# A scan step's eight 128-column matmuls made as sixteen 64-column ones

## The chip, the cores and the metric

The kernel runs on one core of a Trainium2 chip. A core has a matrix engine (TensorE, PE in the rows; its loads of the stationary matrix have a track of their own, PEld), a vector engine (VectorE, DVE), a scalar engine (ScalarE, ACT), GpSimd (POOL) and a queue for transfers (SyncE, SP). They run side by side and wait for one another through semaphores. The metric is the time of one execution on the chip in microseconds (us); less is better.

TensorE multiplies a stationary matrix, which is loaded first (LDWEIGHTS, up to 128 rows by 128 columns), with a moving one that streams past it (MATMUL). The columns of the stationary matrix become the output's partitions in PSUM.

## The reference

The model is a state-space mixer (128 heads of 64, in 8 groups that share B and C), a routed LoRA layer, a causal attention and a second LoRA layer, with a layer norm behind each. Only the mixer's product inside a chunk of 128 tokens matters here:

```python
xch = (hs * dt[..., None]).reshape(b, nc, CHUNK, H, P)
A_cum = jnp.cumsum(A_dt, axis=-1)
L = jnp.exp(_segsum(A_dt))
Y_diag = jnp.einsum('bzlhn,bzshn,bhzls,bzshp->bzlhp', Cc, Bc, L, xch)
...
Y_off = jnp.einsum('bzlhn,bzhpn,bhzl->bzlhp', Cc, prev, jnp.exp(A_cum))
Y = (Y_diag + Y_off).reshape(b, s, H, P) + hs * D[None, None, :, None]
```

`Y_diag` is, for each head, a 128x128 matrix (C times B, times the decay L, masked to the lower triangle) times `dt*x` of that head, 128 tokens by 64.

## The kernel before

The layers run one behind the other: `prologue` (to about 140 us), `scan` (the mixer, to 2077 us), `router_layer`, `attention`, `lora_layer`, `last_norm`. Each engine has its own program in each layer, written out by hand.

**The scan's tiling.** `scan` loops over 8 groups of 16 heads (the first one written out, seven in a loop). A group has 16 steps (`STEPS`): a step is one chunk of 128 tokens for one half of the group's heads, 8 heads. There are 4 chunks to a sequence (`NZ`), and z is the chunk's number within it (0 to 3). So there are 8 x 16 = 128 steps, 32 for each z.

**A step on TensorE** has these parts, each with its line: "hturn" (L533) transposes the step's x; "decay" (L539), twice, makes the exponents `lb` of four heads, from bfloat16 parts with 15 rows; ScalarE and VectorE make the masked matrices `M` of four heads from it (L642, L644, L714). "scan" is first, where z > 0, `ya` from the carried state (L548), then eight products `yd`, one for each head (L555): the stationary matrix is `M` of the head, 128x128 float32, the moving one is `xdt` (dt*x) of the head, 128x64 float32. Where z < 3 a product with `Btok` follows (L561), the new state. "turn" transposes the gated y (L567), and "project" multiplies it with the output weights (L73 to L75 on `ob`). Between these stand the next tiles' projections (L73 to L75 on `pj`, float32 values in a rounded form, "r", three products for each).

**The order** is a list, `scan_order()`, that all engines follow; "scan" of a step stands late in the step behind it. On TensorE the eight products have `ya` (z > 0) or the transposes L567 (z = 0) ahead of them, and L561 (z < 3) or other work (z = 3) behind.

**Who waits.** The last `yd` product raises `yd_ready`. VectorE then adds `yd` to `yb` (L729), from which GpSimd goes on (L790, L793). L561 writes the PSUM bank `ya`, which L548 has written before and VectorE must first have read (L725, `hst`); the wait is for `ya_read`. A float32 matmul shows as two loads and two matmuls in the trace (two passes); one on "r" values or a transpose shows as one of each.

Of the kernel before, what the change touches and what calls it, by code (L numbers as in the profile page):

```python
# [17 lines left out]
P = 128  # L18
# [5 lines left out]
H, HP, NG = 128, 64, 8  # L24
# [17 lines left out]
def after(eng, sem, it, per, n, unit=1):  # L42


    value = (it * per + (n + 1)) * unit
    if not isinstance(value, int) or value > 0:
        eng.wait_ge(sem, value)
# [21 lines left out]
def split3(pe, out, pairs, first=True, last=True):  # L69

    n = len(pairs)
    for i, ((sh, sl), (mh, ml)) in enumerate(pairs):
        pe.matmul(out, sh, mh, start=first and i == 0, stop=False)  # L73
        pe.matmul(out, sh, ml, start=False, stop=False)  # L74
        done = pe.matmul(out, sl, mh, start=False, stop=last and i == n - 1)  # L75
    return done
# [219 lines left out]
def scan(nc, K, D):  # L296
    with ExitStack() as st:
# [17 lines left out]
        xdt = [S.sb(f"xdt{i}", [P, HH, HP]) for i in range(2)]  # L315
# [4 lines left out]
        M = [S.sb(f"M{i}", [P, 4, P]) for i in range(4)]  # L320
# [8 lines left out]
        yd, ya = S.ps("yd"), S.ps("ya")  # L329
# [16 lines left out]
        def pj_wait(eng, sems, g, use, back=0):  # L346


            n = PROJ_USES.index(use)
            after(eng, sems[n % 2], g, NPU // 2, n // 2 - back)  # L350

        def groups(eng, stages, only=None):

            def run(g, order):
                for what, i in order:
                    if i >= 0:
                        stages(g, what, i)
                    elif not (isinstance(g, int) and g == 0):
                        stages(g - 1, what, i + STEPS)
            run(0, ORDER)  # L360
            with eng.Fori(1, NG) as g:
                run(g, ORDER)
            run(NG, [x for x in ORDER if x[1] < 0])

        def bank_of(use):
            return pj[PROJ_USES.index(use) % 2]

        def pj_sem(what, i, sems=None):
            return (sems or pj_ready)[PROJ_USES.index((what, i)) % 2]
# [10 lines left out]
        def tile_of(s):  # L380
            return s % NT
# [112 lines left out]
        @block.tensor  # L494
        def _(pe):
            def xs(t):
                return lambda k: (K.xh[:, k, t], K.xl[:, k, t])

            def stages(g, what, i):
                if what == "tile":  # L500
                    q, kind, j = TILES[i]
                    piece = {"B": 0, "C": 1, "hs": 2 + j // 2 + (6 if q >= 2 else 0)}[kind]
                    after(pe, w_ready, g, NPC, piece)
                    pj_wait(pe, pj_read, g, ("tile", i), 1)
                    w, c = (whs, j) if kind == "hs" else (wbc, int(kind == "C"))
                    x = xs(slice((q % 2) * SEQ, (q % 2 + 1) * SEQ))
                    split3(pe, bank_of(("tile", i))[:, :], [((w["h"][:, k, c * P:(c + 1) * P], w["l"][:, k, c * P:(c + 1) * P]), x(k))
                                                          for k in range(KD)]).then_inc(pj_sem("tile", i), 1)
                elif what == "gate":
                    after(pe, w_ready, g, NPC, 5 if i < 8 else 11)  # L510
                    pj_wait(pe, pj_read, g, ("gate", i), 1)
                    x = xs(slice(tile_of(i) * P, (tile_of(i) + 1) * P))
                    split3(pe, bank_of(("gate", i))[:, :], [(x(k), (wg["h"][:, k, :], wg["l"][:, k, :])) for k in range(KD)]
                           ).then_inc(pj_sem("gate", i), 1)
                elif what == "bturn":
                    after(pe, silu_ready, g, len(TILES), 6 * i)
                    after(pe, tb_read, g, NTU, TURN_USES.index((what, i)) - 1)
                    for z in range(NZ - 1):
                        done = pe.transpose(tb[:, z * P:(z + 1) * P], BT[:, i, z * P:(z + 1) * P], K.ident[:, :])
                    done.then_inc(tb_ready, 1)  # L520
                elif what == "cb":
                    after(pe, silu_ready, g, len(TILES), 6 * i + 1)
                    after(pe, tb_read, g, NTU, TURN_USES.index((what, i)) - 1)
                    for z in range(NZ):
                        c = slice(z * P, (z + 1) * P)
                        done = pe.matmul(tb[:, c], BT[:, i, c], CTr[:, i, c], start=True, stop=True)
                    done.then_inc(tb_ready, 1)
                elif what == "hturn":
                    after(pe, silu_ready, g, len(TILES), LAST_TILE[i // NZ])
                    after(pe, tb_read, g, NTU, TURN_USES.index((what, i)) - 1)  # L530
                    z = i % NZ
                    for j in range(CT):
                        done = pe.transpose(tb[:, j * P:(j + 1) * P], hs[:, j, z * P:(z + 1) * P], K.ident[:, :])  # L533
                    done.then_inc(tb_ready, 1)
                elif what == "decay":
                    s, a = divmod(i, 2)
                    after(pe, row_full[s % 2], g, STEPS // 2, s // 2, 64)
                    after(pe, e_relu, g, 2 * STEPS, i - 1)
                    pe.matmul(lb[:, :], nrow[s % 2][:, a, :], srow[s % 2][:, a, :, :].rearrange("r j l -> r (j l)"),  # L539
                              start=True, stop=True).then_inc(lb_ready, 1)  # L540
                elif what == "scan":
                    q, z = divmod(i, NZ)
                    b = q % 2
                    chunk = slice(z * P, (z + 1) * P)
                    if z > 0:

                        after(pe, ya_read, g, NOU, OFF_USES.index(("off", i)) - 1)
                        pe.matmul(ya[:, :], CTr[:, b, chunk], flat(prev[:, :, :]), start=True, stop=True).then_inc(ya_ready, 1)  # L548
                    after(pe, y0_ready, g, STEPS, i - 1)
                    after(pe, xdt_ready, g, STEPS, i)  # L550
                    for a in range(2):
                        after(pe, m_ready, g, 2 * STEPS, 2 * i + a)
                        for j in range(4):
                            h = 4 * a + j
                            done = pe.matmul(yd[:, h * HP:(h + 1) * HP], M[(2 * i + a) % 4][:, j, :], xdt[i % 2][:, h, :],  # L555
                                             start=True, stop=True)
                    done.then_inc(yd_ready, 1)
                    if z < NZ - 1:
                        after(pe, ya_read, g, NOU, OFF_USES.index(("state", i)) - 1)
                        after(pe, xdec_ready, g, len(STATES), STATES.index(i))  # L560
                        pe.matmul(ya[:, :], Btok[:, b, z, :], flat(xdec[:, :, :]), start=True, stop=True).then_inc(ya_ready, 1)  # L561
                elif what == "turn":
                    after(pe, gated, g, STEPS, i)
                    after(pe, gb_read, g, STEPS, i - 1)
                    y = flat(yb[i % 4][:, :, :])
                    for j in range(CT):
                        done = pe.transpose(gb[:, j * P:(j + 1) * P], y[:, j * P:(j + 1) * P], K.ident[:, :])  # L567
                    done.then_inc(gb_ready, 1)
                elif what == "project":
                    after(pe, w_ready, g, NPC, 7 if i < 8 else 13)  # L570
                    after(pe, gb_read, g, STEPS, i)
                    after(pe, ob_read, g, STEPS, i - 1)
                    split3(pe, ob[:, :], [((gh[i % 2][:, j, :], gl[i % 2][:, j, :]), (wo["h"][:, j, :], wo["l"][:, j, :]))
                                          for j in range(CT)]).then_inc(ob_ready, 1)
            groups(pe, stages)

        @block.scalar
# [907 lines left out]
```

## Time and profile before

| | us |
|---|---|
| median of 3 runs | 3545.38 |
| lowest and highest run | 3544.24 and 3548.56 |
| span of the profiled execution | 3520.1 |
| the rest around the span, against the median | 25.3 |
| of the span: prologue and first loads | 140 |
| of the span: the scan | 1937 |
| of the span: the other layers | 1443 |

TensorE is busy for 89% of the span, VectorE for 60%, ScalarE for 52%, GpSimd for 21%. The span is that of one execution, taken from its first to its last instruction; a run's time holds 25 us more.

### The profile page before, as it was taken

The numbers are of one execution on the slowest core, as the hardware profiler recorded it, in microseconds if no ns is written. First come the engines' busy times: TensorE is split into PE (matmuls) and PEld (weight loads), VectorE is DVE, ScalarE is ACT, GpSimd is POOL, SyncE is SP. The second block draws the span as 40 slices with busy tenths as digits, with TensorE's granted clock in tenths as the row PEclk, the third lists the DMA queues.
The fourth block names the chain that finished last, engine by engine and source line by source line (L and its number), as shares of the span: only waits on it lengthen the run. The fifth ranks groups of instructions, "written<-read, shape, count | busy, mean of one in ns | idle before, by whom it ended". The sixth has DMA issues, their size and how long they took to land. (4 is left out here: it accounts for less than half of the span.)

```text
span 3520.1 us, 49248 instructions
## 1 busy us (share of the span) xinstructions
PE 3123.1 (89%) x14984; PEld 2412.1 (69%) x14984; DVE 2098.5 (60%) x3321; ACT 1842.3 (52%) x3172; POOL 730.8 (21%) x794
## 2 busy tenths in 40 slices
PE   3799999998998998999998977989899898988976
PEld 2576776676776776767766756767777676777764
DVE  4466776676667666666666764545554554555444
ACT  1576685676776675766866741433343333334321
POOL 0224333233333233243242342000000000000002
PEclk8799999999999999999999986999999999999997
DMA  2110011001001001101110000110101001010000
GB/s 82 60 37 17 31 38 34 27 26 46 24 18 46 27 21 40 38 11 38 38 34 27 26 22 24 36 37 13 42 18 36 24 24 36 12 48 12 24 19 33
DMA packets 58940, 109.33 MB, mean 31 GB/s; under 512 B 25584, under 2 KB 31600, under 8 KB 58736
## 3 DMA queue, kind: packets, MB, share of 16 engines
q1 hardware_dynamic: 58736, 106.78, 9.3%
q8 instruction: 107, 1.75, 0.2%
q14 instruction: 97, 0.79, 0.1%
HBM read 100.92 MB, written 5.83 MB: 30 GB/s over the span
## 5 line engine op out<-in xcount | busy, mean ns | idle before, releaser
L692 DVE SCALAR_TENSOR_TENSOR conv<-pj,cw,conv 128x511 f32<-128x511 f32 (+2 forms) x384 | 286.4, 748 | 131.4 <-ACT conv L600 122.3
L714 DVE TENSOR_TENSOR M<-M,cbm 128x512 f32<-128x512 f32 x256 | 203.6, 795 | 250.4 <-ACT M L644 248.3
L778 POOL TENSOR_TENSOR yb<-hst,cf 128x512 f32<-128x512 f32 x128 | 169.2, 1322 | 722.9 <-ACT hst L636 722.9
L1241 ACT ACTIVATE probs<-a_s,nmax 128x128 f32<-128x128 f32 (+3 forms) x256 | 134.4, 527 | 283.1 <-DVE nmax L1275 283.1
L555 PEld LDWEIGHTS yd<-xdt,M 128*128 128x128 f32 x2048 | 247.8, 193 | 46.4 <-issue 46.4
L849 POOL MEMSET norm_eps<- 128x1 f32 x4 | 0.4, 98 | 1279.5 <-POOLq L1060 1235.6
L555 PE MATMUL yd<-xdt,M 128*128 128x64 f32 x2048 | 244.3, 273 | 0.0
L600 ACT ACTIVATE conv<-pj,cb,cw 128x512 f32<-128x512 f32 x128 | 99.6, 778 | 258.7 <-PE pj L75 247.9
L73 PE MATMUL ob<-wo_h,gh 128*128 128x512 f32 x512 | 213.9, 418 | 20.8 <-DVE wo_l L677 18.1
L73 PE MATMUL pj<-xh,whs_h 128*128 128x512 f32 x512 | 216.6, 423 | 15.3 <-DVE conv L692 13.6
L73 PE MATMUL pj<-wg_h,xh 128*128 128x512 f32 x512 | 217.6, 425 | 0.0
L793 POOL TENSOR_TENSOR yb<-yb,sgate 128x512 f32<-128x512 f32 x128 | 188.7, 1475 | 97.0 <-DVE yb L729 86.6
L644 ACT ACT_TABLE_LOAD x160 | 205.3, 1283 | 2.8
L790 POOL TENSOR_TENSOR yb<-yb,hst 128x512 f32<-128x512 f32 x96 | 123.8, 1289 | 385.4 <-DVE yb L729 385.4
L74 PE MATMUL pj<-wg_l,xh 128*128 128x512 f32 x512 | 203.7, 398 | 0.0
L75 PE MATMUL pj<-wg_h,xl 128*128 128x512 f32 x512 | 202.5, 396 | 0.0
L75 PE MATMUL ob<-wo_h,gl 128*128 128x512 f32 x512 | 202.5, 395 | 0.0
L74 PE MATMUL ob<-wo_l,gh 128*128 128x512 f32 x512 | 202.0, 394 | 0.0
L75 PE MATMUL pj<-xh,whs_l 128*128 128x512 f32 x512 | 202.0, 394 | 0.0
L74 PE MATMUL pj<-xl,whs_h 128*128 128x512 f32 x512 | 200.7, 392 | 0.0
L706 DVE TENSOR_TENSOR xdt<-hst,cf 128x512 f32<-128x512 f32 x128 | 138.6, 1083 | 82.7 <-ACT hst L636 80.7
L642 ACT ACTIVATE M<-lb 128x512 f32<-128x512 f32 x256 | 152.3, 595 | 55.7 <-PE lb L539 55.7
(276 smaller groups left out, 8384.1 us busy)
## 6 DMA issues: line engine op xcount, KB each, us to landing
raw<-in_scan_pieces SPq DMA_DIRECT2D x96, 512.0 KB, 4.2
araw<-in_attention_pieces SPq DMA_DIRECT2D x64, 512.0 KB, 3.3
nrow<-scratch_n_row SPq DMA_DIRECT2D x384, 2.0 KB
raw<-in_bc_pieces SPq DMA_DIRECT2D x16, 256.0 KB, 2.7
scratch_coef<-coef SPq DMA_DIRECT2D x1, 2112.0 KB, 9.6
cf<-scratch_coef SPq DMA_DIRECT2D x16, 132.0 KB, 2.6
x_raw<-in_xT SPq DMA_DIRECT2D x1, 2048.0 KB, 9.3
acc<-in_x SPq DMA_DIRECT2D x1, 2048.0 KB, 14.7
```

Source lines behind the costliest of these rows:

```text
L73: pe.matmul(out, sh, mh, start=first and i == 0, stop=False)
L74: pe.matmul(out, sh, ml, start=False, stop=False)
L75: done = pe.matmul(out, sl, mh, start=False, stop=last and i == n - 1)
L555: done = pe.matmul(yd[:, h * HP:(h + 1) * HP], M[(2 * i + a) % 4][:, j, :], xdt[i % 2][:, h, :], start=True, stop=True)
L642: act.activation(e, lb[:, :], ACT.Relu).then_inc(e_relu, 1)
L644: act.activation(e, e, ACT.Exp, scale=-1.0).then_inc(e_ready, 1)
L692: dve.scalar_tensor_tensor(conv[i % 2][:, shift:], bank_of((what, i))[:, 0:SEQ - shift], w[:, 3 - shift:4 - shift], conv[i % 2][:, shift:] ...
L706: dve.tensor_tensor(xdt[i % 2][:, :, :], hst[i % 2][:, :, :], coef(half, DT, tile_of(i)), ALU.mult).then_inc(xdt_ready, 1)
L714: dve.tensor_tensor(M[i % 4][:, :, :], M[i % 4][:, :, :], cbm[:, (s // NZ) % 2, s % NZ, :].unsqueeze(1).broadcast_to([P, 4, P]), ALU.mult) ...
L778: pool.tensor_tensor(yb[i % 4][:, :, :], hst[i % 2][:, :, :], coef(half, SKIP, 0), ALU.mult).then_inc(hsd_ready, 1)
L793: pool.tensor_tensor(flat(yb[i % 4][:, :, :]), flat(yb[i % 4][:, :, :]), sgate[i % 4][:, :], ALU.mult).then_inc(gated, 1)
L1241: act.activation(probs[i % 4][:, 0:width], sb_[i % 2][:, 0:width], ACT.Exp, bias=nmax[:, i:i + 1], accum_out=rsum[:, i:i + 1]).then_inc(s_ ...
```

## The change

Each of the eight products of a step is written as two, the first with columns 0 to 63 of the head's `M` as the stationary matrix and PSUM partitions 0 to 63 as the output, the second with columns 64 to 127 and partitions 64 to 127. The moving matrix is the same 128x64 both times. The semaphore is raised once, by the last of the sixteen. Nothing else changes: the order of all other instructions on every engine, the tiles and the transfers are the same. The values computed are the same too.

```diff
@@ -552,8 +552,9 @@
                         after(pe, m_ready, g, 2 * STEPS, 2 * i + a)
                         for j in range(4):
                             h = 4 * a + j
-                            done = pe.matmul(yd[:, h * HP:(h + 1) * HP], M[(2 * i + a) % 4][:, j, :], xdt[i % 2][:, h, :],
-                                             start=True, stop=True)
+                            for rows in (slice(0, HP), slice(HP, P)):
+                                done = pe.matmul(yd[rows, h * HP:(h + 1) * HP], M[(2 * i + a) % 4][:, j, rows], xdt[i % 2][:, h, :],
+                                                 start=True, stop=True)
                     done.then_inc(yd_ready, 1)
```

With it the lines behind L555 move down by one: the products are L556 in the changed kernel, L561 becomes L562, L567 becomes L568, L729 becomes L730.

## Rows read from the trace of the kernel before

**Rows 1.** The page: span, busy time of each engine, TensorE and its clock in 40 slices

```profile
span 3520.1 us, 49248 instructions
...
PE 3123.1 (89%) x14984; PEld 2412.1 (69%) x14984; DVE 2098.5 (60%) x3321; ACT 1842.3 (52%) x3172; POOL 730.8 (21%) x794
...
PE   3799999998998998999998977989899898988976
...
PEclk8799999999999999999999986999999999999997
```

**Rows 2.** Stretches: window, length, PE busy, granted clock, DMA share, GB/s

```profile
140.00:2077.00 1937.00, 1817.23 (x8729) 0.98 0.09 29
```

**Rows 3.** What TensorE waited for in the scan: us in total, times, longest

```profile
PE lb L539 <- ACT M L642: 33.5, 39, 3.4
PE pj L73 <- DVE wbc_l L681: 25.6, 7, 4.2
PE ya L561 <- DVE hst L725: 23.4, 24, 1.7
PE ob L73 <- DVE wo_l L677: 18.1, 14, 2.2
```

**Rows 4.** Line 555: duration of one in ns (min/median/max), first and last start

```profile
L555 PEld LDWEIGHTS yd<-xdt,M x2048: 187/192/333, 140.4 to 2075.0; 128*128 128x128 f32 x187
L555 PE MATMUL yd<-xdt,M x2048: 217/275/475, 140.4 to 2075.0; 128*128 128x64 f32 x187
```

**Rows 5.** Timeline of a z = 3 step: start, length (us), engine, line, count

```profile
1031.47 1.02 PE L548 MATMUL ya<-prev,CT 128*128 128x512 f32 x2
...
1031.90 0.19 PEld L555 LDWEIGHTS yd<-xdt,M 128*128 128x128 f32 x1 [0.24 <-issue]
1032.33 1.89 PE L555 MATMUL yd<-xdt,M 128*128 128x64 f32 x16
1032.33 1.75 PEld L555 LDWEIGHTS yd<-xdt,M 128*128 128x128 f32 x15 [0.24 <-issue]
...
1034.00 0.19 PEld L73 LDWEIGHTS pj<-xh,whs_h 128*128 128x128 f32 x1
...
1034.11 0.19 PEld L74 LDWEIGHTS pj<-xl,whs_h 128*128 128x128 f32 x1
```

**Rows 6.** Timeline of a z = 1 step, matmuls and loads

```profile
1009.47 0.60 PE L567 MATMUL gb<-ident,yb 128*128 128x128 f32 x4
1009.90 1.02 PE L548 MATMUL ya<-prev,CT 128*128 128x512 f32 x2
1010.76 1.89 PE L555 MATMUL yd<-xdt,M 128*128 128x64 f32 x16
...
1012.54 0.30 PEld L561 LDWEIGHTS ya<-xdec,Btok 128*128 128x128 f32 x2
```

**Rows 7.** Timeline of a z = 0 step, loads and the first product

```profile
999.73 1.86 PEld L555 LDWEIGHTS yd<-xdt,M 128*128 128x128 f32 x16
1001.51 0.30 PEld L561 LDWEIGHTS ya<-xdec,Btok 128*128 128x128 f32 x2
...
999.84 1.90 PE L555 MATMUL yd<-xdt,M 128*128 128x64 f32 x16
```

**Rows 8.** Timeline around the 15-row product L539, matmuls, then loads

```profile
1005.74 0.60 PE L533 MATMUL tb<-ident,hs 128*128 128x128 f32 x4
1006.27 0.38 PE L539 MATMUL lb<-srow,nrow 15*128 15x512 bf16 x1
...
1006.26 0.09 PEld L539 LDWEIGHTS lb<-srow,nrow 15*128 15x128 bf16 x1 [0.17 <-issue]
1006.58 0.19 PEld L73 LDWEIGHTS ob<-wo_h,gh 128*128 128x128 f32 x1 [0.23 <-issue]
1006.69 0.19 PEld L74 LDWEIGHTS ob<-wo_l,gh 128*128 128x128 f32 x1
```

**Rows 9.** Timeline in the attention: a bfloat16 product with all 128 rows

```profile
2602.32 0.33 PE L1169 MATMUL a_s<-k_h,q_h 128*128 128x256 f32 x1
...
2602.49 0.10 PEld L1170 LDWEIGHTS a_s<-maskb,identb 128*128 128x128 bf16 x1
```

**Rows 10.** Line 729: what VectorE's addition waited for

```profile
  PE yd L555: 16.8, 41
```

## The prediction

> **What bounds the kernel now.** First the page: TensorE is busy for 89% of the span and in the scan's slices nearly all the time, at the upper of its clock's two levels [rows 1]. The stretch of the scan says it closer: 1817 of 1937 us busy, granted clock 0.98 [rows 2]; what is left is waits of some tens of us in all [rows 3]. So in the scan time on TensorE is time of the kernel, unless a wait right behind takes it in. VectorE hardly waits for `yd` (16.8 us in 41 of 128 steps [rows 10]), so when `yd` comes matters less than how long TensorE is taken by it.
>
> Then the eight products themselves. There are 16 passes, each a load and a matmul [rows 4]. In the z = 3 step a load starts when the matmul ahead of it starts to stream: the fifteen later loads begin at 1032.33 and the last of them ends 1.75 later, so it begins at 1032.33 + 1.75 - 0.19 = 1033.89, and (1033.89 - 1032.33) / 14 = 0.111 us lies between two. L73's load is at 1034.00 and L73 streams when the next load starts, at 1034.11. The group takes 1034.11 - 1032.33 = 1.78 us = 16 x 0.111 [rows 5]. What sets the 0.111? Not the streaming of 64 columns: L548 streams 512 float32 columns twice in 1010.76 - 1009.90 = 0.86 us, 0.84 ns a column, so 64 columns take 0.054 [rows 6]. A load of 128 columns that nothing hides costs 1006.69 - 1006.58 = 0.11 us [rows 8], 0.86 ns a column. So **the loads set the pace**: each takes 0.111 us and the matmul beside it uses half of that. And nothing is lost at the group's ends where no wait comes in: its first load, at 1031.90, lies under L548's second pass, and L73's load under the last pass [rows 5].
>
> **The change part by part.**
>
> Pace. The passes become 32, each with a load of 64 columns and a matmul of 64 columns. The trace has no load of fewer than 128 columns. Since a load goes by the column at the speed of streamed data (0.86 against 0.84 ns above), half a load should take 0.056, and streaming takes 0.054, so a pass is 0.056 and 32 of them are 1.79: **the same as before, no gain and no loss**. The bounds: 0.111 a pass if a half load costs a whole one (that is 1.78 us a step more), and, below, half of 0.056 a pass on average if the two halves run side by side (0.89 less). I take 0.056, as the rows on both kinds of streaming give it. For the size of a load the Trainium skill's page "TensorE: Matmul & The Clock Gate", section "LDWEIGHTS (loading the stationary operand)", says that its time goes by the columns, not the rows; nothing here shows it yet.
>
> The group's ends. The halves use one part of the array's columns at a time, and every other product uses them all. The nearest row for such a change of shape is L539, which uses 15 rows of the array. The four transposes ahead of it stream from 1005.74 on for 0.43 us (so long do four take in rows 6: 1009.90 - 1009.47), to 1006.17; the record of 0.60 is 0.17 longer than that, the way through the array. L539's load starts only at 1006.26: 0.09 after the streaming ended, where a load otherwise starts before it ended. On the way out, L539's record ends at 1006.65, its streaming 0.17 before, at 1006.48, and L73's load starts at 1006.58: 0.10 later, and then the whole load of 0.11 is uncovered [rows 8]. A change of type alone doesn't do that: L1169's record ends at 2602.65, so its streaming at 2602.48, and the bfloat16 load with all 128 rows starts at 2602.49 [rows 9]. I take it that **a change of the array's shape empties it: 0.09 us and an uncovered load each way**. On this the Trainium skill's page "TensorEngine Tiling (Array Packing)", section "Key Properties", says that a change of the tiling mode drains the engine; the rows of L539 agree, and without it the ends would cost nothing.
>
> The sum of a step. After: 0.09 + 0.056 (first half load, uncovered) + 31 x 0.056 + 0.054 (last streaming) + 0.09 + 0.11 (the next load, uncovered) = 2.14 us. Before 1.78, in the z = 3 step and the z = 0 step alike (999.84 to the second load of L561, 1001.51 + 0.11 = 1001.62 [rows 7]). That is **0.36 us more**. In the z = 1 step the group takes 1012.65 - 1010.76 = 1.89 before, since L561's load had not been let go until 1012.54 [rows 6]: 0.25 more.
>
> How many of each. 32 steps with z = 0 and 32 with z = 3 pay 0.36: 23 us. Of the 64 with z = 1 or 2, 24 have L561 waiting for VectorE's `hst` for 23.4 us, about 1 us each [rows 3]; there the longer group only shortens the wait: nothing. The other 40 are between the two cases, 0.25 to 0.36, say 0.3: 12 us. Together 35 us. Of what remains, TensorE's other waits (33.5 us for `M` in 39 places, 18.1 for `wo_l` in 14 [rows 3]) may take in a little; VectorE and GpSimd go on from `yd` themselves and come later as well, so I take off only 2. The prologue, the other layers and the transfers are untouched. So 33 us on the profiled execution's 3520.1 us, or on the median, 25.3 above it: 3545.4 + 33 = **3578 us**. With the bounds of this case (ends costing 0.04 to 0.13 us each way, a pass 0.054 to 0.058) it is 3558 to 3600.
>
> **The rivals.**
>
> 1. The halves run side by side (faster). They use different columns of the array and different partitions of PSUM, so nothing they touch is shared but the moving data. For it: the loads set the pace and the array's own streaming is half idle. Against it: a load starts in the trace when the matmul ahead of it has begun to stream, never earlier; for a second half to go along with the first, its load would have to pass a matmul that still waits. If it holds, 16 pairs take 16 x 0.056 = 0.89, and with the ends 0.35 more, 1.24 against 1.78: 0.54 less. 64 steps give 35 us; in those with z = 1 or 2 `hst` lets L561 go at about 1012.54 whatever `yd` does, so I count 5 there: 3505 us, or 3478 if the ends cost nothing. The same page on tiling says in that section that different tiles can load and multiply in parallel; by that it would be this time.
>
> 2. A half is not prefetched across the change of position (much slower). The mechanism: the first load of each half waits until the other half has stopped streaming, 15 times a step, so 15 x 0.054 = 0.8 us more with the load uncovered; it decides as soon as the loads of the two positions cannot be open at once. Some of it goes into the 23.4 us of waits: 128 x (0.36 + 0.8) less about 20 is 130 us, 3675 us. If the array empties at each change too, 15 x 0.09 more, it is 3840. For it: L539's rows show that a change of shape isn't prefetched; against it: the halves have the same shape and differ only in place. The Trainium skill's page "TensorE: Matmul & The Clock Gate", section "The mechanism", says that a load overlaps running matmuls only where the row group differs; here loads overlap matmuls of the same 128 rows all along [rows 5], and so I give it little.
>
> 3. A half load costs a whole one, or a load and a matmul can't be issued faster than the closest row shows, 0.108 us for a pair (the four transposes). Then 32 x 0.11 = 3.5 us, 1.8 more beside the ends: 128 x 2.1 less 23 is 250 us, 3795 us.
>
> 4. The ends cost nothing: using part of the array's columns, unlike part of its rows, empties nothing and leaves the loads covered, and 32 x 0.056 is 16 x 0.111: 3545 to 3549 us.
>
> **How the numbers follow.** The forecast's case 0.44, side by side 0.23, not prefetched 0.13 (most of it at 3675), a whole load 0.10, no cost 0.10. A range of 3490 to 3695 holds the first and the last, most of rival 1 and the cheaper form of rival 2, about eight in ten; the forecast's own range is 3558 to 3600. A change of about 0.2%, 7 us, is what a measurement of this kernel can tell. Faster by more is rival 1 alone, 0.23; within 0.2% is rival 4 and the edge of the forecast's case, 0.10; slower is the rest, 0.67.
>
> **What would show it.** In the changed kernel's line for the products: 4096 loads and matmuls. In the timeline of a z = 3 step: 32 passes, with about 1.75 us from the first matmul's start to the last's (0.89 for rival 1, 2.6 or more for rivals 2 and 3). The first load would start about 0.09 us after L548's last streaming, not under it, and L73's load 0.09 after the last product's, with the next load 0.11 behind. The wait of L561 for `hst` would fall from 23.4 us. The scan would be about 33 us longer and every other layer the same. The forecast is wrong if the passes keep any other distance than 0.056, since 32 x 128 of them make 10 ns worth 41 us, or if the loads at the ends are still covered.

## The result and the profile after

| | before | changed | ratio, 95% interval |
|---|---|---|---|
| first comparison, median us | 3546.66 | 3507.52 (3498.49 to 3519.92) | 0.990 (0.988 to 0.993) |
| second comparison | 3541.77 | 3509.23 (3504.30 to 3516.38) | 0.991 (0.990 to 0.993) |

The changed kernel is faster by 0.9%, some 32 to 39 us. The forecast was 3578 us, slower; the measured time is close to that of rival 1 (3505 us), which stood at 0.23.

The page of the changed kernel, the lines that answer to [rows 1]:

```profile
span 3508.3 us, 53344 instructions
...
PE 3064.9 (87%) x17032; PEld 2309.5 (66%) x17032; DVE 2096.4 (60%) x3321; ACT 1841.2 (52%) x3172; POOL 725.4 (21%) x794
```

There are 2048 more loads and 2048 more matmuls, and TensorE is busy for 58 us less. The line of the products (duration of one in ns, min/median/max) and a step with z = 3 from its timeline, as in [rows 4, 5]:

```profile
L556 PEld LDWEIGHTS yd<-xdt,M x4096: 132/138/227, 139.6 to 2061.9; 128*64 128x64 f32 x196
L556 PE MATMUL yd<-xdt,M x4096: 222/222/369, 139.6 to 2062.0; 128*64 128x64 f32 x196
...
1026.24 1.02 PE L548 MATMUL ya<-prev,CT 128*128 128x512 f32 x2
1027.20 1.15 PE L556 MATMUL yd<-xdt,M 128*64 128x64 f32 x32
...
1028.28 0.19 PEld L73 LDWEIGHTS pj<-xh,whs_h 128*128 128x128 f32 x1
1028.39 0.19 PEld L74 LDWEIGHTS pj<-xl,whs_h 128*128 128x128 f32 x1
```

A group's 32 matmuls take 1.15 us with the last one's whole record, so the last starts 1.15 - 0.22 = 0.93 after the first. That is 16 x 0.058 us for 32 matmuls, two in each 0.058. L548's second pass has streamed at 1026.24 + 0.86 = 1027.10; the first half load stands with the first matmul, at 1027.20, 0.10 later and not under L548 as in [rows 5]; L73 streams when the load behind it starts, at 1028.39. The products take 1028.39 - 1027.10 = **1.29 us, where it was 1.78**.

What TensorE waits for in the scan, next to [rows 3] (us in total, times, longest):

```profile
PE ya L562 <- DVE hst L726: 63.9, 62, 2.4
PE lb L539 <- ACT M L643: 35.4, 54, 1.4
PE pj L73 <- DVE wbc_l L682: 25.8, 7, 4.2
PE ob L73 <- DVE wo_l L678: 13.3, 12, 1.1
```

The wait for `hst` has grown from 23.4 us in 24 steps to 63.9 us in 62. A z = 1 step's timeline, next to [rows 6], shows why:

```profile
1004.75 1.02 PE L548 MATMUL ya<-prev,CT 128*128 128x512 f32 x2
...
1005.70 1.15 PE L556 MATMUL yd<-xdt,M 128*64 128x64 f32 x32
...
1006.10 0.69 DVE L745 TENSOR_TENSOR gl<-gb,gh 128x512 fp32r<-128x512 f32 x1 [0.28 <-ACT gh L649]
...
1006.71 0.68 DVE L726 TENSOR_TENSOR hst<-ya,cf 128x512 f32<-128x512 f32 x1
...
1007.51 0.30 PEld L562 LDWEIGHTS ya<-xdec,Btok 128*128 128x128 f32 x2 [0.80 <-issue]
```

`yd` is through at 1005.70 + 1.15 = 1006.85, but VectorE makes `gl` first, and `hst` reads `ya` until 1007.39; L562 can start at 1007.51. From L548 to that load it is 2.76 us; before it was 1012.54 - 1009.90 = 2.64 [rows 6]. In these steps the shorter products bring nothing. In every step that waits here, `gl` runs on VectorE right ahead of `hst`.

### The profile page after: what moved, and what is told of

The parts are those of the page before. It is cut to its first block and busy times, and to the rows that moved or that the text cites. A ratio compares the mean times of both kernels' runs of the same rounds, so it can differ in the third digit from the quotient of the medians.

```text
span 3508.3 us, 53344 instructions
## 1 busy us (share of the span) xinstructions
PE 3064.9 (87%) x17032; PEld 2309.5 (66%) x17032; DVE 2096.4 (60%) x3321; ACT 1841.2 (52%) x3172; POOL 725.4 (21%) x794
## 5 line engine op out<-in xcount | busy, mean ns | idle before, releaser
L779 POOL TENSOR_TENSOR yb<-hst,cf 128x512 f32<-128x512 f32 x128 | 159.2, 1244 | 728.8 <-ACT hst L637 728.8
L73 PE MATMUL pj<-xh,whs_h 128*128 128x512 f32 x512 | 216.8, 423 | 17.7 <-DVE conv L693 16.2
L73 PE MATMUL ob<-wo_h,gh 128*128 128x512 f32 x512 | 213.3, 417 | 16.0 <-DVE wo_l L678 13.3
L73 PE MATMUL pj<-wg_h,xh 128*128 128x512 f32 x512 | 221.6, 433 | 0.0
L556 PEld LDWEIGHTS yd<-xdt,M 128*64 128x64 f32 x4096 | 130.5, 138 | 78.4 <-issue 67.8
L562 PE MATMUL ya<-xdec,Btok 128*128 128x512 f32 x192 | 112.8, 671 | 64.2 <-DVE hst L726 63.9
```

What stands on the lines that cost most here:

```text
L556: done = pe.matmul(yd[rows, h * HP:(h + 1) * HP], M[(2 * i + a) % 4][:, j, rows], xdt[i % 2][:, h, :], start=True, stop=True)
L779: pool.tensor_tensor(yb[i % 4][:, :, :], hst[i % 2][:, :, :], coef(half, SKIP, 0), ALU.mult).then_inc(hsd_ready, 1)
```

## The experiments

**A second profile of both kernels.** The profiled execution of before had a span 25 us under the median of its runs. Was that the profile's doing?

> The kernel before once more, for a second profile of it. Its profiled execution had a span of 3520 us where the timed runs have a median of 3547 us; the changed kernel's runs are 1.9 us above their spans. If the first profile was merely a short execution, this one has a span nearer 3543 us and the scan's groups take about 250 us each. If a profile always shortens it, the span is 3520 us again.

Its span is 3530.5 us with a run of 3532.24 us, and all its runs are about 2 us above their spans. So the first one was a short execution, and the 25 us that the table of before calls "the rest around the span" are mostly the difference between one execution and another. The time goes with TensorE's clock: in 25 runs of the kernel before the mean granted clock goes from 0.949 (3551.5 us) to 0.958 (3526.5 us), and a line through all of them has 2.5 us for each 0.001. The first profile's execution had 0.959. This is needed below.

> The changed kernel once more, for a tighter ratio. Theory (two positions open at once): a load waits only for its own half of the columns, matmuls start in program order, so the last pass of one half and the first pass of the next run together; 17 slots of 0.058 us, 0.93 us from the first to the last start in each step, as in its first profile. Time 3500 to 3515 us. If the first result was a matter of the chip, the time is within 0.2% of the kernel before.

3509.23 us, ratio 0.991 (0.990 to 0.993).

**The halves apart.** A position is, from here on, the half of the array's columns that a product uses, with the half of the PSUM partitions that it writes. Is it the neighbour at the other position or the narrow product that gains? Here all first halves of four heads come first:

```diff
-for j in range(4):
-    h = 4 * a + j
-    for rows in (slice(0, HP), slice(HP, P)):
+for rows in (slice(0, HP), slice(HP, P)):
+    for j in range(4):
+        h = 4 * a + j
```

> Same products of 64 columns, but in each four heads all first halves come ahead of all second halves. Two positions open, matmuls in order: only 3 neighbours of 32 passes differ in position, 29 slots of 0.058 us, 1.64 us from the first to the last start; with the emptied array at both ends that is the blind forecast's step (2.1 us in all), 3570 to 3580 us. Rival (a pass of half the width is simply shorter, whatever stands beside it): 0.93 us from first to last start and 3507 us.

```profile
1022.31 1.02 PE L548 MATMUL ya<-prev,CT 128*128 128x512 f32 x2
...
1023.27 1.54 PE L556 MATMUL yd<-xdt,M 128*64 128x64 f32 x32
...
1024.85 0.19 PEld L74 LDWEIGHTS pj<-xl,whs_h 128*128 128x128 f32 x1
```

From the first to the last start it is 1.54 - 0.22 = 1.32 us, neither 1.64 nor 0.93; the step takes 1024.85 - 1023.17 = 1.68 us. The time is 3512.51 us, ratio 0.992 (0.990 to 0.995). Both theories miss the step. The time is within the noise of the second one's 3507 us, which is luck, as its step of 0.93 us is not there.

**The halves in twos.** The order within four heads is now first halves of two heads, second halves of the two, and again:

```diff
-for j in range(4):
-    h = 4 * a + j
-    for rows in (slice(0, HP), slice(HP, P)):
+for j, lo in ((0, 0), (1, 0), (0, HP), (1, HP), (2, 0), (3, 0), (2, HP), (3, HP)):
+    h, rows = 4 * a + j, slice(lo, lo + HP)
```

> Same products of 64 columns, in the order first halves of two heads, second halves of the same two, and so on. Two positions open, matmuls in order: 7 neighbours differ in position, 25 slots of 0.058 us, 1.40 us from first to last start, and a time between the two, 3535 to 3550 us. If loads and matmuls could pass one another freely between the two positions, as many would run together as in the changed kernel: 0.93 us and 3507 us; if a pass is simply shorter, the same.

```profile
1021.57 1.02 PE L548 MATMUL ya<-prev,CT 128*128 128x512 f32 x2
...
1022.53 1.20 PE L555 MATMUL yd<-xdt,M 128*64 128x64 f32 x32
...
1023.76 0.19 PEld L74 LDWEIGHTS pj<-xl,whs_h 128*128 128x128 f32 x1
```

First to last start 0.98 us, the step 1.33 us, time 3506.65 us, ratio 0.990 (0.988 to 0.992): nearly as good as alternating. The theory's 1.40 us and 3535 to 3550 us did not come. So the two positions run together although four passes of one stand ahead of four of the other.

**One position.** The same 16 narrow products, all written to partitions 0 to 63, so that every pass is at the same place of the array. The second halves overwrite the first ones, so the output is not the model's; the first step of all keeps whole products:

```diff
-done = pe.matmul(yd[rows, h * HP:(h + 1) * HP], M[(2 * i + a) % 4][:, j, rows], xdt[i % 2][:, h, :],
+done = pe.matmul(yd[0:HP, h * HP:(h + 1) * HP], M[(2 * i + a) % 4][:, j, rows], xdt[i % 2][:, h, :],
```

> Every product of 64 columns writes partitions 0 to 63, so the second halves land on the first ones (the output is not the reference's; only the first step of all keeps whole products). Same number, size and order of loads and matmuls as the changed kernel, but all at one position of the array. If the gain comes from the two positions running side by side: passes 0.058 us apart, 1.81 us from first to last start, the array emptied at both ends, some 33 us over the kernel before, 3570 to 3580 us. If narrower products or smaller loads gain by themselves: 0.93 us and 3507 us.

```profile
1042.17 1.02 PE L548 MATMUL ya<-prev,CT 128*128 128x512 f32 x2
1043.13 2.08 PE L560 MATMUL yd<-xdt,M 128*64 128x64 f32 x32
...
1043.12 1.94 PEld L560 LDWEIGHTS yd<-xdt,M 128*64 128x64 f32 x32 [0.76 <-issue]
...
1045.24 0.19 PEld L74 LDWEIGHTS pj<-xl,whs_h 128*128 128x128 f32 x1
...
PE ya L566 <- DVE hst L730: 8.4, 8, 1.4
```

First to last start 2.08 - 0.22 = 1.86 us (1.81 expected); the first record holds its own load, so the pace is better read from the loads: the last starts at 1043.12 + 1.94 - 0.14 = 1044.92, and 31 distances in 1.80 us are 0.058 each, as expected. The step takes 1045.24 - 1043.03 = 2.21 us. The gain is gone, so it comes from the two positions side by side, not from narrower products. (Neighbours also write the same output here. Where they don't, in the halves apart, the first passes go at the same pace; see the windows below.) The time is 3545.55 us, ratio 1.001 (1.000 to 1.003), not the 3570 to 3580 expected: the step that the forecast had described, yet 5 us more and not 33.

What goes on when the halves are apart can be read by counting the `yd` matmuls under way in short windows: window, length, busy (count), clock, DMA. First the halves apart, from the group's start, then one position likewise:

```profile
1023.26:1023.54 0.28, 0.27 (x4) 1.00 0.00 0
1023.54:1023.84 0.30, 0.30 (x12) 1.00 0.00 0
1023.84:1024.10 0.26, 0.26 (x13) 1.00 0.00 0
```

```profile
1043.12:1043.40 0.28, 0.27 (x4) 1.00 0.00 0
1043.40:1043.70 0.30, 0.30 (x8) 1.00 0.00 0
1043.70:1043.98 0.28, 0.28 (x8) 1.00 0.00 0
```

For 0.28 us, while the first position has its first passes, both go alike; from then on the kernel with the halves apart has 12 and 13 under way, one position 8 and 8. Eight passes of the first position stand ahead; one position alone would need 8 x 0.058 = 0.47 us for them. So the second position's matmuls begin while some of the first position's still wait: three, by the single records, in which the second position starts at 1023.555 and the last three passes of the first at 1023.608, 1023.662 and 1023.720. The passes that then run together belong to different heads (the first position's third and fourth, the second's first) and stream different `xdt`, so the gain doesn't need the two to share their moving matrix.

**Quarters.** If two positions run together, do four?

```diff
-for rows in (slice(0, HP), slice(HP, P)):
-    done = pe.matmul(...)
+for lo in range(0, P, 32):
+    rows = slice(lo, lo + 32)
+    done = pe.matmul(...)
```

> Each head in four products of 32 columns, at four positions. The halves put apart showed that a matmul at one position may start ahead of earlier ones that wait at the other, some four passes ahead. If that holds for four positions, four passes run together and a pass is as long as its 64 streamed columns, 0.054 to 0.058 us: 16 slots, about 0.9 us from first to last start, and 3500 to 3515 us. If no more than two run together: 32 slots, 1.8 us, 3570 us. If instructions can't be issued that fast (16 in 0.11 us), something between.

```profile
1031.70 1.02 PE L548 MATMUL ya<-prev,CT 128*128 128x512 f32 x2
1032.66 1.10 PE L557 MATMUL yd<-xdt,M 128*32 128x64 f32 x64
...
1033.79 0.19 PEld L74 LDWEIGHTS pj<-xl,whs_h 128*128 128x128 f32 x1
...
PE ya L563 <- DVE hst L727: 67.2, 63, 2.5
```

64 passes start within 1.10 - 0.22 = 0.88 us, four together, 16 such groups, every 0.88 / 15 = 0.059 us at most; if a load of 32 columns takes half of one of 64 (an estimate), the 64 streamed columns (0.054, by [rows 6]) set the pace now. Issuing keeps up: 128 instructions in 0.94 us of load records. The step takes 1033.79 - 1032.56 = 1.23 us, 0.06 less than with halves. But the time is 3526.88 us, ratio 0.995 (0.993 to 0.997), more than with halves and outside the 3500 to 3515 expected, with a mean clock of 0.947 in its runs against 0.9535.

**What the ends cost.** Only the last head, or only the last four, in halves:

```diff
-for rows in (slice(0, HP), slice(HP, P)):
+for rows in (slice(0, HP), slice(HP, P)) if h == 7 else (slice(0, P),):   # last head
+for rows in (slice(0, HP), slice(HP, P)) if a == 1 else (slice(0, P),):   # last four
```

> Seven heads of a step as whole products, only the last in two halves. Theory (the array is emptied for 0.09 us, with an uncovered load, at each change of shape, however few halves stand between): a step takes 14 x 0.111 + 0.09 + 0.056 + 3 x 0.058 + 0.09 + 0.11 = 2.07 us where nothing waits, 0.29 more than before; time 3540 to 3555 us, since part of it goes into the wait for hst. Rival (the cost of the ends grows with the number of halves): the step stays near 1.8 us and the time at 3540 us or below.

> Four heads of a step whole, the last four in halves. Same theory: 8 x 0.111 + 0.09 + 0.056 + 9 x 0.058 + 0.09 + 0.11 = 1.76 us, what four heads gain side by side being just what the two changes of shape cost; time within 0.3% of the kernel before, 3530 to 3545 us. If the time followed the number of halved heads alone, it would lie midway to the changed kernel, about 3524 us.

The last head's:

```profile
1039.78 1.02 PE L548 MATMUL ya<-prev,CT 128*128 128x512 f32 x2
1040.64 1.93 PE L556 MATMUL yd<-xdt,M 128*128 128x64 f32 x18
...
1042.61 0.19 PEld L74 LDWEIGHTS pj<-xl,whs_h 128*128 128x128 f32 x1
```

The last four's:

```profile
1026.38 1.02 PE L548 MATMUL ya<-prev,CT 128*128 128x512 f32 x2
1027.24 1.61 PE L556 MATMUL yd<-xdt,M 128*128 128x64 f32 x24
...
1028.89 0.19 PEld L74 LDWEIGHTS pj<-xl,whs_h 128*128 128x128 f32 x1
...
PE ya L562 <- DVE hst L726: 36.3, 45, 2.0
```

The steps take 1042.61 - 1040.64 = 1.97 us and 1028.89 - 1027.24 = 1.65 us, each 0.1 under the sum expected. Two terms of about 0.06 were too much in it: behind a whole product, whose pass is 0.111 us with only 0.054 of streaming, a part of the emptying falls into time that was idle anyway; and the halves take one turn of 0.058 less, as both positions start together. One halved head costs 0.19 us a step, so the cost lies in the ends and not in the number of halves. The times are 3541.74 us, ratio 1.000 (0.999 to 1.002), and 3510.47 us, ratio 0.992 (0.989 to 0.994). The second missed its range of 3530 to 3545 us by 20: with only 0.13 us off the step it does nearly as well as the whole change.

**hst ahead of gl.** On VectorE, in the steps z = 1 and 2, the read of `ya` (L725) goes ahead of the `gl` (L744) of the step before it; z = 3 stays as it was:

```diff
 elif what == "turn":
+    if (i + 1) % NZ in (1, 2):
+        from_start(g, i + 1)      # the waits and the tensor_tensor of hst, moved from "scan"
     after(dve, gh_ready, g, STEPS, i)
```

> The kernel before, with VectorE's hst (L725) of the steps z = 1 and 2 ahead of gl (L744) of the step behind, so that it reads ya 0.6 us or more earlier. Theory (hst holds L561 in a few steps only): the wait of 22 us goes to under 5, and the time falls by 10 to 20 us, 3522 to 3532 us against 3542. Rival (gl's users wait instead, ob and gb): no change.

> The changed kernel with hst of the steps z = 1 and 2 ahead of gl. Theory (shorter products run into the wait of L562 for hst, 64 us in 62 steps, which eats more than half of what they save there): the wait falls below 25 us and the time by 25 to 45 us, to 3465 to 3485 us. Rival (the scan is held by another chain of ScalarE and VectorE at 245.6 us a group): the wait goes elsewhere and the time stays at 3507 us.

Without the halves it brings 3532.73 us, ratio 0.999 (0.997 to 1.001): the wait falls from 22.0 to 11.2 us, that for `wo_l` rises from 20.4 to 36.4, and no gain is certain (10 to 20 us were expected). With the halves it is 3494.03 us, ratio 0.988 (0.986 to 0.990), 15 us under the changed kernel, where 25 to 45 were expected. The wait, changed kernel with `hst` first:

```profile
PE ya L562 <- DVE hst L677: 34.1, 31, 1.8
PE ob L73 <- DVE wo_l L686: 24.9, 11, 2.4
```

Half of the 63.9 us is gone, in half of the steps. In 23 of the 31 left VectorE is still at the sums `acc` of the output when `hst` could run; one of them:

```profile
560.49 1.45 DVE L757 SCALAR_TENSOR_TENSOR acc<-gacc,rms,acc 128x512 f32<-128x512 f32 x1 [0.18 <-POOL rms L809]
561.87 0.68 DVE L677 TENSOR_TENSOR hst<-ya,cf 128x512 f32<-128x512 f32 x1
...
562.68 1.12 PE L562 MATMUL ya<-xdec,Btok 128*128 128x512 f32 x2 [1.77 <-DVE hst L677]
```

**The fastest.** Last, the move of `hst` with four halved heads, beside the one with eight:

> Four heads whole and four in halves, with hst of the steps z = 1 and 2 ahead of gl. Theory (the wait of L562 for hst is what holds these steps; 36 us without the move): it falls below 20 us and the time by 10 to 20 us from 3510, to 3490 to 3500 us. Rival (its gain is already all that the scan lets through): 3510 us.

> The changed kernel with hst ahead of gl, again, on the chip of the kernel beside it. If its lead over the changed kernel is real, its ratio to the kernel before is 0.987 to 0.989 again, about 3494 us; against last_four_hst it should be even or a few us ahead, since its steps with z = 0 and 3 are 0.37 us shorter each, 24 us in all, part of which the clock takes back.

With four heads 3506.55 us, ratio 0.990 (0.989 to 0.992): the wait fell to 15.2 us, that for `wo_l` rose to 30.2, and the time hardly moved (3490 to 3500 us were expected). With eight 3492.64 us, ratio 0.986 (0.984 to 0.988). This one, all heads in halves and `hst` first, is the fastest found, 1.3% under the kernel before.

## Why the prediction was wrong

**The step that failed is the pace.** The forecast said that 32 passes of 0.056 us follow one another, "the same as before, no gain and no loss". They go two by two: 0.93 us from first to last start. With one position they do follow one another, 0.058 apart, so the length of a pass was right (0.056) and the order was not. The reason for holding rival 1 low was that "a load starts in the trace when the matmul ahead of it has begun to stream, never earlier". That was read from rows in which every product uses all columns, and those could not show whether a load may pass a waiting matmul at another place. It may. So may a matmul: if matmuls started only in the program's order, the halves apart would need 29 turns, 28 x 0.058 = 1.62 us; they need 1.32.

The Trainium skill's page "TensorEngine Tiling (Array Packing)", section "Key Properties", says that different tiles can load and multiply in parallel; by that rule it was rival 1, and the trace agrees, with two matmuls in each 0.058 us. The Trainium skill's page "TensorE: Matmul & The Clock Gate", section "The mechanism", says that matmuls start in strict order and that loads overlap them only where the row group differs; here all products have the same rows, and the 1.32 us above speaks against the strict order, the 0.93 us and the loads in [rows 5] against the other. The measurement decides.

**The ends were right.** The array is emptied: the first half load comes 0.10 us after L548's streaming (0.09 forecast), L73's load after the last product's, and both are uncovered. One position gives the whole step, 2.21 us against the forecast 2.14; the difference is 31 x 0.002 in the pace. Rival 1's step, with the same ends, was put at 1.24 and is 1.29.

**The number of steps that gain was right in kind.** The z = 0 and 3 steps were to gain 35 us in rival 1 and those with z = 1 and 2 next to nothing, since `hst` holds L562. 64 x (1.78 - 1.29) is 31 us, and the wait for `hst` grew by 63.9 - 23.4 = 40 us, which takes all that these 64 steps would have saved (31 us) and a little more (2.76 against 2.64 us in the rows above). That the wait is the cause is borne out by moving `hst` in the changed kernel: 15 us come free.

**From a step to the time the sum was wrong.** It took 33 us for 0.36 a step; one position has this step and costs 5 us (0 to 9). The wait for `hst` is not the reason: it fell from 22.0 to 8.4 us, 14 us, and the forecast had counted 11 for it (128 x 0.36 is 46, of which it kept 35). The clock is one: the sum had no term for it, and it rose. For the stretch of the scan the profiles show it as 0.98 in before (second profile), 0.99 with one position and 0.96 with quarters:

```profile
140.00:2077.00 1937.00, 1816.58 (x8656) 0.98 0.09 29
...
140.00:2077.00 1937.00, 1832.56 (x10588) 0.99 0.09 29
...
140.00:2077.00 1937.00, 1772.64 (x14684) 0.96 0.09 30
```

| kernel | z = 3 step, us | wait for hst, us | mean clock, median of runs | median us | ratio |
|---|---|---|---|---|---|
| before | 1.78 | 22.0 | 0.954 | 3540 | |
| one position | 2.21 | 8.4 | 0.962 | 3545.55 | 1.001 |
| last head | 1.97 | 19.6 | 0.9545 | 3541.74 | 1.000 |
| halves apart | 1.68 | 34.9 | 0.9585 | 3512.51 | 0.992 |
| last four | 1.65 | 36.3 | 0.9565 | 3510.47 | 0.992 |
| halves in twos | 1.33 | 59.4 | 0.955 | 3506.65 | 0.990 |
| changed | 1.29 | 63.8 | 0.9535 | 3509.23 | 0.991 |
| quarters | 1.23 | 67.2 | 0.947 | 3526.88 | 0.995 |

At 2.5 us for 0.001, one position has 20 us from its higher clock; without them it would stand 25 us over the kernel before, near the forecast's 33. Quarters have 17 us from their lower clock, and would else stand with the halves; their own ten runs bear it out, from 3534.50 us at 0.943 to 3504.57 at 0.958. That the clock moves so is measured; that the 2.5 us, found between runs of one kernel, holds between kernels is an estimate, and why a kernel's clock is higher or lower wasn't tried apart.

**What stays open.** The halves apart and the last four gain 27 to 29 us by a step that is only 0.10 to 0.13 us shorter, 6 to 8 us in 64 steps; the clock gives some 11 and 6 us more. Of the 10 and 15 us left, TensorE's other waits in the scan hold a part. Here are those for `wo_l` and `conv` in the second profile of before and in the last four:

```profile
PE ob L73 <- DVE wo_l L677: 20.4, 12, 2.2
...
PE pj L73 <- DVE conv L692: 9.4, 7, 1.8
...
PE ob L73 <- DVE wo_l L678: 11.3, 10, 1.1
...
PE pj L73 <- DVE conv L693: 5.4, 7, 1.6
```

That is 13 us less, while the wait for `M` grew by 3.5: some 10 of the 15. With the halves apart the two stand at 17.0 and 6.3, some 6 of the 10. The rest, 4 to 5 us, is less than the intervals can tell. Two executions at the same clock, 0.959, agree with it: the first profile of before (3520.1 us) and that of the halves apart (3508.6) are 11.5 us apart, not 27. Why these waits fell was not tried.

## What to carry over

Where small loads set the pace of TensorE, make neighbouring products use different columns of the array, and change its shape rarely: here it cost about 0.1 us and an uncovered load each way. Rows in which every instruction competes for one place say nothing about instructions that use two, so price such a change by both models and, where one short run can tell, run it. Ask next which wait takes the time up: here VectorE's order did, and once the products were halved, moving one instruction was worth another 15 us. Note the clock of every run, too: by the estimate above a longer step ran at a higher one, which hid most of its cost.

## What was not expected of the hardware

- Passes at two positions ran together even with four of one ahead of four of the other (0.98 us against 0.93), but not fully with eight ahead (1.32 us): the second began when three of the first's passes had yet to start.
- Four positions start 64 matmuls and 64 loads in 0.88 us, 0.059 us at most for four, hardly more than the streaming of one.
- The kernel's time follows the mean granted clock from run to run, 3526.5 us at 0.958 and 3551.5 at 0.949, and between the kernels here its median goes from 0.947 (quarters) to 0.962 (one position).
